# A fourth PSUM bank for exponentials, a ring of 20 tiles, u widened by 32-row matmuls, and D's diagonals loaded per unit

**Trace summary.** How to read it: one execution, slowest core, us unless ns; L and a number is a source line. 1 busy time by engine, 2 the same in 40 slices (tenths; PEclk the granted TensorE clock), 3 DMA queues, 4 the chain that set the end, 5 groups by cost and what they waited for, 6 DMA issues and landing times. The chain is left out here.

```text
span 2449.0 us, 25077 instructions
## 1 busy us (share of the span) xinstructions
PE 1939.8 (79%) x6774; PEld 933.7 (38%) x6774; DVE 1945.4 (79%) x1887; ACT 1431.6 (58%) x2169; POOL 1497.6 (61%) x1188
## 2 busy tenths in 40 slices
PE   6787779688978889788978889688878877685586
PEld 2343234334424344334423344234324342233375
DVE  0889999889978899789978898789978898993003
ACT  3666566566665766566665766566665766562321
POOL 0668776667666676667766676667666676762000
PEclk9998889899989989799989989799988988787787
DMA  4123232424232332324232332324242222321152
GB/s 141 40 73 100 71 98 61 130 79 125 69 132 81 104 100 61 134 78 126 69 131 78 100 107 60 135 72 127 70 135 68 69 76 51 114 82 38 64 181 69
DMA packets 117031, 226.52 MB, mean 92 GB/s; under 512 B 10318, under 2 KB 42830, under 8 KB 115100
## 3 DMA queue, kind: packets, MB, share of 16 engines
q1 hardware_dynamic: 116892, 224.92, 31.0%
HBM read 131.55 MB, written 26.21 MB: 64 GB/s over the span
## 5 line engine op out<-in xcount | busy, mean ns | idle before, releaser
L1220 DVE TENSOR_TENSOR_SCAN ring<-PA,carry,bx 128x512 f32<-128x512 f32 x1024 | 1255.1, 1265 | 192.4 <-ACT PA L1129 104.6
L1410 POOL TENSOR_TENSOR ring<-ring,crep 128x1024 f32<-128x1024 f32 x512 | 1206.5, 2356 | 40.9
L1129 ACT ACTIVATE PA<-dx,acol 128x512 f32<-128x512 f32 x1024 | 689.7, 686 | 506.4 <-DVE ring L1220 458.6
L1208 DVE TENSOR_TENSOR bx<-UX,brep 128x1024 f32<-128x1024 f32 x512 | 614.8, 1202 | 77.4 <-PE UX L804 41.6
L1407 POOL COPY carry<-ring 128x2 f32<-128x2 f32 x512 | 107.8, 211 | 518.4 <-DVE ring L1220 518.2
L804 PE MATMUL UX<-u,sel 128*128 128x512 f32 x512 | 304.0, 679 | 122.0 <-DVE bx L1208 79.4
L816 PE MATMUL PY<-ring,gather 128*32 128x512 f32 x2048 | 273.6, 656 | 55.0 <-POOL ring L1410 55.0
L711 PE MATMUL PD<-xc,cdiag 128*128 128x512 f32 x512 | 236.0, 597 | 8.8 <-ACT xc L1039 6.7
L711 PE MATMUL PD<-xT,w 128*128 128x512 f32 x384 | 182.5, 615 | 30.4 <-ACT hid L1061 21.9
L804 PEld LDWEIGHTS UX<-u,sel 128*128 128x128 f32 x512 | 103.0, 214 | 248.7 <-issue 194.6
L722 PE MATMUL PD<-w,hid 128*128 128x256 f32 x768 | 197.2, 396 | 0.0
(11 more groups left out here) (109 smaller groups left out, 1713.3 us busy)
## 6 DMA issues: line engine op xcount, KB each, us to landing
dx<-delta SPq DMA_DIRECT2D x256, 256.0 KB, 4.2
brep<-bc_d SPq DMA_DIRECT2D x64, 256.0 KB, 3.8
crep<-bc_d SPq DMA_DIRECT2D x64, 256.0 KB, 3.2
cdiag<-in_cdiag SPq DMA_DIRECT2D x14, 1024.0 KB, 6.0
p<-in_L_attn_x SPq DMA_DIRECT2D x16, 512.0 KB, 5.2
w<-in_h1w SPq DMA_DIRECT2D x16, 512.0 KB, 5.2
w<-in_h2w SPq DMA_DIRECT2D x16, 512.0 KB, 4.1
winx<-in_winT SPq DMA_DIRECT2D x14, 512.0 KB, 4.9
```

What stands on the lines that cost most here:

```text
L1129: act.activation(PA[:, g % 3, :], dx[:, k % 3, :], ACT.Exp, scale=acol[:, layer(s), i:i + 1]).then_inc(S["a_ok"], 1)
L1208: dve.tensor_tensor(bx[:, pair % 3], UX[:, k % 2, :].unsqueeze(1).broadcast_to([P, 2, TC]), brep[:, h:h + 2, :], ALU.mult).then_inc(S["bx_ ...
L1220: dve.tensor_tensor_scan(ring[:, g % RING, :], PA[:, g % 3, :], bx[:, g // 2 % 3, g % 2, :], carry[:, layer(s), i:i + 1], ALU.mult, ALU.ad ...
L1410: pool.tensor_tensor(ring[:, g:g + 2, :], ring[:, g:g + 2, :], crep[:, h:h + 2, :], ALU.mult).then_inc(S["mul"], 1)
```

**Timings so far.**

| | before |
|---|---|
| time, median of 3 runs | 2451.34 us (2449.47 to 2456.17) |
| profiled execution | 2450.91 us |
| its span in the trace | 2449.0 us |
| VectorE busy | 1945.4 us (79%) |
| TensorE busy | 1939.8 us (79%) |
| GpSimd busy | 1497.6 us (61%) |
| ScalarE busy | 1431.6 us (58%) |
| first and last bx product start | 58.5 us, 2214.1 us |
| granted TensorE clock, mean | 0.883 |

**Task.**

```python
# x: (1, 4096, 256) f32.  Layer 0: two Mamba blocks (ED 512, D_STATE 16) times the gate of expert 1.
def _mamba_block(x, norm_w, Win, conv_w, conv_b, Wx, Wdt, bdt, A_log, Dp, Wout):
    xn = x * rsqrt(mean(x * x, axis=-1) + EPS) * norm_w
    xc, z = split(xn @ Win.T, 2, axis=-1)
    xc = silu(causal_depthwise_conv(xc, conv_w) + conv_b)        # 4 taps
    dt, Bm, Cm = split(xc @ Wx.T, [64, 80], axis=-1)
    delta = softplus(dt @ Wdt.T + bdt)
    deltaA = exp(delta[..., None] * -exp(A_log))
    BX = (delta * xc)[..., None] * Bm[:, :, None, :]
    hs = scan(h = deltaA * h + BX)                               # along the 4096 positions
    y = einsum('bln,blen->ble', Cm, hs) + Dp * xc
    return (y * silu(z)) @ Wout.T

xn = layernorm(x)
s = xn + block(xn, layer 0);  s = s + block(s, layer 1)
x = x + s * silu(relu(xn @ W1[1] + b1[1]) @ W2[1] + b2[1])
# Layer 1: a tanh recurrence over 4096 positions, gated by silu of eight GELU experts.
```

**Modification.** PA has four banks and UX one; the exponentials wait for a scan one step further back. VectorE makes bx for two pairs at a time, after the scans of every second pair, and both read the same UX. A widening waits for all products of the widening before it, is issued one step later, and contracts the 32 rows of u that it needs. The ring has 20 tiles. D times xc is put into PY at step 12 of a group, not at the start of the next one. D's diagonals are kept for one layer and loaded when the layer changes. Some loads of SyncE are issued later, after the loads of B and C. The order of the jobs in units ahead of a layer-0 unit, and the plan's figures, are changed. At the end, PA takes the part of UX.

```diff
-RING = 18
+RING = 20
+NPA = 4
...
-        out = [dl[2], h2b[0], dl[3], h2b[1]] if late is not None else dl[2:]
-        out += rows_out + [z[0], trn[0], z[1], trn[1], z[2], trr[0], z[3], trr[1]]
-        out += [x_head[0], x_head[1], conv[0], x_head[2], conv[1], x_head[3], conv[2], conv[3]]
-        out += [(("f1", c, m), 2, 30) for m in range(MF)] + [(("dbc", head), 4, 36)]
-        return out + [(("f2", c, 0), 5, 38), (("dl", head, 0), 1, 40), (("f2", c, 1), 5, 40), (("dl", head, 1), 1, 46)]
+        out = [dl[2], h2b[0], dl[3]] if late is not None else dl[2:]
+        out += rows_out + [z[0], trr[0], z[1], trr[1], z[2], x_head[0], z[3], x_head[1]] + (h2b[1:] if late is not None else [])
+        out += [x_head[2], conv[0], x_head[3], conv[1], trn[0], conv[2], trn[1], conv[3]]
+        out += [(("f1", c, m), 2, 30) for m in range(3)] + [(("dbc", head), 4, 36), (("f1", c, 3), 2, 30)]
+        return out + [(("dl", head, 0), 1, 40), (("f2", c, 0), 5, 38), (("dl", head, 1), 1, 46), (("f2", c, 1), 5, 40)]
...
-    if step % 16 == 0:
-        return 0.0
-    return 0.2 if step % 16 == 2 else 1.1 if step % 4 == 2 else 2.0
+    if step % 16 in (0, 2):
+        return 0.1
+    if step % 16 == 1:
+        return 1.7
+    return 1.1 if step % 16 in (3, 12) else 1.2 if step % 4 == 3 else 2.1
...
-        UX = psum("UX", [P, 2, TC])
-        PA = psum("PA", [P, 3, TC])
+        UX = psum("UX", [P, TC])
+        PA = psum("PA", [P, NPA, TC])
...
+            def load_ddiag(unit):
+                wait(sp, "dd_ok", ET * unit)
+                sp.dma_start(ddiag[:], a["ddiag"][layer(unit)]).then_inc(ddiag_in, 16)
...
+                if post is not None:
+                    yield 3
+                    load_h1(post, 0)
+                    load_h2(post, 0)
...
-                if post_chunk(s + 1) is not None:
-                    yield 61
-                    load_post(post_chunk(s + 1))
-                    load_h1(post_chunk(s + 1), 0)
-                    load_h2(post_chunk(s + 1), 0)
...
                     for h in range(2):
                         load_c(s + 1, h)
+                if changes(s + 1):
+                    load_ddiag(s + 1)
+                if post_chunk(s + 1) is not None:
+                    load_post(post_chunk(s + 1))
...
-                wait(pe, "bx_ok", 2 * (k - 1))
-                pe.matmul(UX[:, k % 2, :], sel[:, q, :], u[:, et % 2, :], start=True, stop=True).then_inc(S["ux_ok"], 1)
+                wait(pe, "bx_ok", 2 * k)
+                rows = slice(CH * q, CH * q + CH)
+                pe.matmul(UX[:], sel[rows, :], u[rows, et % 2, :], start=True, stop=True, tile_position=(CH * q, 0)).then_inc(S["ux_ok"], 1)
...
-                if step % 4 == 2:
+                if step % 4 == 3:
                     k = NCT * s + step // 4 + 2
                     if k < NCT * NU:
                         widen_u(k)
                 e, r = divmod(NG * s + step, 16)
-                e -= 1
-                if e >= 0:
-                    if r == 0:
-                        keep_skip(e)
-                        sum_states(e, 0)
-                        sum_states(e, 1)
-                    if r == 2:
-                        sum_states(e, 2)
-                        sum_states(e, 3)
+                if r == 12:
+                    keep_skip(e)
+                if e and r in (0, 2):
+                    sum_states(e - 1, r)
+                    sum_states(e - 1, r + 1)
...
-                wait(act, "scan", g - 2)
-                act.activation(PA[:, g % 3, :], dx[:, k % 3, :], ACT.Exp, scale=acol[:, layer(s), i:i + 1]).then_inc(S["a_ok"], 1)
+                wait(act, "scan", g - NPA + 1)
+                act.activation(PA[:, g % NPA, :], dx[:, k % 3, :], ACT.Exp, scale=acol[:, layer(s), i:i + 1]).then_inc(S["a_ok"], 1)
...
             bx_pair(0)
+            bx_pair(1)
             for s in range(NU):
                 lanes = [pace(gates(s)), pace(rest(s))]
                 for p in range(NP):
-                    if p + 1 < NP:
-                        bx_pair(NP * s + p + 1)
                     scan(s, 2 * p)
                     scan(s, 2 * p + 1)
+                    if p % 2 == 0 and NP * s + p + 2 < NP * NU:
+                        bx_pair(NP * s + p + 2)
+                        bx_pair(NP * s + p + 3)
                     for upto in lanes:
                         upto(2 * p + 1)
                 for upto in lanes:
                     upto(NG)
-                if s + 1 < NU:
-                    bx_pair(NP * (s + 1))
...
-    sel = np.zeros((P, 4, P), np.float32)
-    for q in range(4):
-        sel[:, q, :] = part[:, None] == CH * q + part[None, :] // SG
+    sel = (part[:, None] % CH == part[None, :] // SG).astype(np.float32)
```

More of the change, by code:

```diff
@@ L174, in burst_after, with reads @@
             or name[0] == "f2" and name[2] == 1)
+def reads(name):
+    kind, n, m = (name + (0,))[:3]
+    return {"x": [("trr", n, 1)], "cv": [("x", n, m)], "dbc": [("cv", n, ET - 1)], "dl": [("dbc", n)],
+            "wi": [("tr2", n, 1)], "h1": [("tr2", n, 1)], "f1": [("trn", n, 1)], "f2": [("f1", n, MF - 1)],
+            "h2a": [("h1", n, 3)], "h2b": [("h1", n, 7)]}.get(kind, [])
 def plan():
     steps, ends = {}, {}
-    free, bursts = [0.0] * BANKS, []
+    free, bursts, made = [0.0] * BANKS, [], {}
     for s in range(NU):
@@ L187, in plan @@
             bank = JOB[name] % BANKS
-            at = max(at, float(first), free[bank])
+            at = max([at, float(first), free[bank]] + [made.get(other, 0.0) - NG * s for other in reads(name)])
             own = []
@@ L207, in plan @@
             free[bank] = max(at, taken) + (1.2 if name[0] == "dl" else 0.8)
+            made[name] = NG * s + free[bank]
             if burst_after(name):
                 bursts.append(label + 1)
+                made[name] = NG * s + max(at, label - 1.5) + BURST
         free = [x - NG for x in free]
@@ L271, in build @@
         ident = sb(top, "ident", [P, P])
-        sel = sb(top, "sel", [P, 4, P])
+        sel = sb(top, "sel", [P, P])
         gather = sb(top, "gather", [P, CH])
@@ L281, in build @@
         carry = sb(top, "carry", [P, NL, NG])
-        ddiag = sb(top, "ddiag", [P, NL, ET, P])
+        ddiag = sb(top, "ddiag", [P, ET, P])
         cdiag = sb(top, "cdiag", [P, ET, KC, P])
@@ L346, in build @@
         winx_in, winz_in, wout_in, cdiag_in = sem("winx_in"), sem("winz_in"), sem("wout_in"), sem("cdiag_in")
-        wx_in, wdt_in, acol_in = sem("wx_in"), sem("wdt_in"), sem("acol_in")
+        wx_in, wdt_in, acol_in, ddiag_in = sem("wx_in"), sem("wdt_in"), sem("acol_in"), sem("ddiag_in")
         w1_in, w2_in = sem("w1_in"), sem("w2_in")
@@ L630, in _ @@
             load_wdt(0)
-            for dst, name in ((sel, "sel"), (gather, "gather"), (ddiag, "ddiag"), (wiT, "wiT")):
+            for dst, name in ((sel, "sel"), (gather, "gather"), (wiT, "wiT")):
                 sp.dma_start(dst[:], a[name]).then_inc(w_in[1], 16)
+            load_ddiag(0)
             load_winz(0)
@@ L654, in _ @@
                         load_c(s + 1, h)
+                if changes(s + 1):
+                    load_ddiag(s + 1)
+                if post_chunk(s + 1) is not None:
+                    load_post(post_chunk(s + 1))
             last = NCH - 1
+            load_h1(last, 0)
+            load_h2(last, 0)
             load_post_x(last)
@@ L802, in widen_u @@
                 wait(pe, "u_ok", ET * s + et + 1)
-                wait(pe, "bx_ok", 2 * (k - 1))
-                pe.matmul(UX[:, k % 2, :], sel[:, q, :], u[:, et % 2, :], start=True, stop=True).then_inc(S["ux_ok"], 1)
+                wait(pe, "bx_ok", 2 * k)
+                rows = slice(CH * q, CH * q + CH)
+                pe.matmul(UX[:], sel[rows, :], u[rows, et % 2, :], start=True, stop=True, tile_position=(CH * q, 0)).then_inc(S["ux_ok"], 1)
             def keep_skip(e):
-                l, et = layer(e // ET), e % ET
+                et = e % ET
                 wait(pe, "gate", e)
-                pe.matmul(PY[:], ddiag[:, l, et, :], xc[:, xslot(e // ET, et), :], start=True, stop=True).then_inc(S["dd_ok"], 1)
+                pe.wait_ge(ddiag_in, 16 * layer_loads(e // ET))
+                pe.matmul(PY[:], ddiag[:, et, :], xc[:, xslot(e // ET, et), :], start=True, stop=True).then_inc(S["dd_ok"], 1)
             def sum_states(e, j):
@@ L840, in _ @@
                 straight(job(-1, name))
-            pe.wait_ge(w_in[1], 16 * 4)
+            pe.wait_ge(w_in[1], 16 * 3)
             widen_u(0)
@@ L849, in _ @@
                 upto(NG)
-            keep_skip(ET * NU - 1)
             for j in range(4):
@@ L859, in _ @@
                 job_taken(pe, ("h2b", NCH - 1, h))
-            wait(pe, "bx_ok", NP * NU)
+            wait(pe, "scan", NG * NU)
             def rnn_bank(n, m):
-                return (PD, UX)[n % 2][:, m, 0:NSEG]
+                return (PD, PA)[n % 2][:, m, 0:NSEG]
             for n in range(SEGL - 1 + VERIFY):
@@ L902, in _ @@
```

(14 more changed lines are left out.)

**Forecast.** The prediction took VectorE to bound the sweep, with TensorE close behind. From 2451 us it took 125 off, added 40 for new waits, giving 2366, and allowed 4 for diagonal loads: 2370 us, range 2320 to 2435.

**Effect.** New time over old: 1.0055, so slower.

The changed kernel takes 2465.58 us (median of 7 runs, 2459.06 to 2471.18) against 2449.51 us beside it: ratio 1.0055, 95% interval 1.0037 to 1.0073. It is slower, by 16 us. The profiled execution has a span of 2465.8 us.

The account below looks back on a forecast made before the run.

Parts of the forecast that it names:

- the 32-row matmul: TensorE's widening of u with 32 rows: same 512 columns as before, so given nothing in the sum.
- What bounds the sweep: VectorE, 3.73 us a pair against GpSimd's 2.36 us; only shortening waits ahead of scans or products gains.
- The ring: 20 tiles move the scans' wait for freed tiles (PY's sums) two scans later, 2.5 us: 65 us off.
- The fourth bank: PA's added bank lets ScalarE run one scan, 1.27 us, further ahead, shortening exponential waits: about 60 us off.
- The return: TensorE close behind makes ScalarE's exponentials late: about a third of the 125 us comes back as waits, 40 us.
- the diagonals: Loads of D's diagonals: an allowance of 4 us added to the forecast time.
- brep: Products' wait for B's tile, loaded ahead of the next unit's other loads: 10 us off at best, nothing summed.
- The rival named for slower: One UX bank, widening behind the sums, 0.6 us late at 256 groups: adds 154 us, about 2524 us; slower 0.10.

**Why the prediction was wrong.**

The forecast was 2370 us, faster by 81 us, with a chance of 0.83 for faster; measured was 2465.58 us, slower by 0.55%.

**The main cause is the 32-row matmul.** The prediction said of it: the same 512 columns, so it gets nothing. That is the step that failed. With u widened by 128-row matmuls and all else of the change kept (but D's first diagonal loaded alone and used for all four), the kernel took 2412.94 us, 53 us less than the changed one and 1.7% faster than before. That time lies inside the forecast range of 2320 to 2435 us, though the gain is half of the 81 us. Put alone into the kernel before, the 32-row matmul made it 34 us slower (2487.07 against 2452.67 us), and TensorE busy 95 us longer. The shortest widening instructions take the same time in both kernels, 587 and 590 ns; what a widening of two instructions loses among 128-row tiles are 390 ns around its two borders. In the traces the weights of the 32-row tile, and of the first 128-row tile after it, are not loaded during the matmul before, as those of the others are: 0.76 us pass without a load, against 0.24 us. About a third of TensorE's added busy time is not this but a lower clock: the mean granted clock was 0.864 to 0.869 with the 32-row matmul alone in the kernel before and 0.883 to 0.888 without it, and why is not shown. (An estimate: with busy time at the lower clock counted at half, it grows by 61 of the 95 us.) The Trainium skill, "TensorEngine Tiling (Array Packing)", section Tiling Modes, says: "Changing tiling mode (not just tile) drains the TensorE". The trace agrees in that the distance between starts grows from 429 to 522 and 518 ns where the mode changes; it also grows, to 533 ns, one matmul further on. The sign and near enough the size stood in the trace of before as well, where TensorE goes from 128-column tiles to the 32-column tiles of the sums: 0.76 us without a load there, and starts 520 to 525 ns apart. The Trainium skill, "TensorE: Matmul & The Clock Gate", section LDWEIGHTS, says that a weight load's time goes by its columns and not by its rows; here too the trace agrees, with 184 ns for the 32-row load and 190 ns for the 128-row one, so fewer rows gave next to nothing back.

**What bounds the sweep.** The prediction took VectorE as the bound and said that whatever does not shorten a wait ahead of a scan or a product gains nothing. No run speaks against that for gains, but it misled about losses: TensorE, with 49.1 us of waits for products and 32.5 us for GpSimd in 1500 us, was named as close behind and counted only as a return on the gain. Those two waits were called most of its room; they are 82 of the 252 us that it waited there. Its slack takes up only a part of what is put on it: in the kernel before, 95 us more of TensorE cost 34 us, and in the changed one 92 us more cost 53 us. In the changed kernel 47% of the chain of work that ended last is TensorE's and 21% VectorE's; with 128-row widenings they are 34% and 30%.

**The ring: 65 us were given, 3 measured, not clear of noise.** With 128-row widenings, 20 tiles took 2412.94 us and 18 took 2416.00 us, intervals overlapping. The waits for PY did go, from 87.5 to 0.4 us, as forecast, but with 18 tiles they are only 10.5 us as well, so the ring was not what removed most of them. The forecast took a wait's total as the price of removing it; the reading that fits the rows is that the engine behind the wait, TensorE, stayed late and showed up at the next thing it delivers, UX.

**The fourth bank: 60 us were given, 26 to 37 measured.** With PA back to three banks and UX to two, and nothing else undone, the kernel took 26 us more with 32 rows (2491.47 us) and 37 us more with 128 rows (2449.98 us). The sign was right, the size about twice too large; the waits for exponentials themselves move by 11 and 13 us only. It was also nearly the whole gain of the change: with it and without 32-row matmuls the kernel stands 1.7% below before, without either it stands at 0.9983 of before.

**The return and the diagonals: 40 and 4 us were given.** The gain forecast ahead of the return was 125 us, and with 128 rows the kernel ended 40 us below the kernel before (2412.94 against 2452.67 us), so some 85 us of it did not come: about twice the return that was allowed. For the loads of D's diagonals no wait shows among those of TensorE in the changed kernel.

**brep, the tile of B: nothing was put on the sum, and the products' wait for it went from 35.0 to 44.8 us.** Taking other loads out of the way did not help. SyncE's queue ahead of such a wait, in the kernel before and then in the changed one:

```profile
706.98 0.38 SPq L518 DMA_DIRECT2D g_d<-gb  x1
...
711.81 3.10 SPq L433 DMA_DIRECT2D brep<-bc_d  x4
```

```profile
711.48 0.33 SPq L532 DMA_DIRECT2D g_d<-p  x1
712.42 0.38 SPq L536 DMA_DIRECT2D g_d<-gb  x1
712.90 0.55 SPq L441 DMA_DIRECT2D dx<-delta  x1
713.55 4.04 SPq L447 DMA_DIRECT2D brep<-bc_d  x4
```

The loads of brep stand behind two stores of g, which wait for ScalarE's silu of g, and that for TensorE's last results. The loads now go out 1.1 us after the start of the second store and not 4.8 us, but the store itself starts 5.4 us later. The wait behind them is 6.4 us before and 6.0 us after. What the row has grown by is one new wait of 6.9 us, at 197 us, and five of 0.6 to 1.1 us where the second product follows.

**The rival named for slower** was a widening that comes late at each of 256 groups by 0.6 us because of the single bank and its place behind the sums. Its row is there: 124.6 us of waits for UX. But neither part of its reason is the cost. With two banks and 32 rows they stayed at 125.9 us. With 128 rows and the widening issued ahead of the sums they went from 102.9 to 43.4 us, 39.9 of it the one wait at the start, so its place does make the wait; but the time grew by 13 us. That wait was where TensorE's lateness was seen, not its price. The chance of 0.10 for slower was given for this reason, and nothing in the sum stood for the 32-row matmul.

What stays open is what the place of D's part in PY, the order of the loads, the products in twos and the order of jobs are worth one by one; with the old banks and 128 rows they come, with the ring, to 0.2% together.

**What to carry to other kernels.**

A matmul of fewer rows between full ones is not free even where its columns are the same: read the start-to-start distance of its neighbours, not only its own duration, and count both borders. A trace may hold such a border already, between other tiles. Where two engines are each busy some 80% of the time and feed each other in circles, as here, a wait's total is no price: 87.5 us of one name went off the list, and the lateness of the same engine came back under another. Before banking a wait, ask which engine was late there, and whether the change gives that engine less to do.

**What the runs showed of the hardware.**

Two 32-row float32 matmuls of 512 columns between 128-row ones took TensorE 390 ns longer than two 128-row ones at full clock, with starts 522, 533, 518 and 533 ns apart instead of 429 ns. Neighbours that are shorter pay it too: the 256-column matmul right behind a widening is 320 ns from the next start instead of 216 ns. The one behind that is back at the usual distance. At the lower clock the four distances are 991, 1016, 986 and 1014 ns (medians of 8 places in the changed kernel), where 128-row matmuls start 854 ns apart, so some 590 ns more.
